# The first batch of the layer-0 experts gated and scattered inside attention, its results loaded and normed inside the tiles

**Profile.** The page is one execution under the profiler, slowest core; times in us unless marked ns, Lnnn a source line. Parts: engine busy times, 40 slices in busy tenths (PEclk is TensorE's granted clock), DMA queues, the critical chain, the costliest instruction groups (busy, mean ns, idle before and its releaser), DMA issues.

```text
span 996.7 us, 21767 instructions
## 1 busy us (share of the span) xinstructions
PE 890.4 (89%) x7984; PEld 444.7 (45%) x7984; DVE 806.9 (81%) x1676; ACT 610.7 (61%) x932; POOL 452.7 (45%) x716
## 2 busy tenths in 40 slices
PE   4779999999999999994958899999999999997983
PEld 2322222222222222684955455555555555553982
DVE  6689999999999993453665888899899998986575
ACT  7557777777777778521326466565666666654941
POOL 3042010000000004034541399997878787786594
PEclk9779999999999999956988999999999999999997
DMA  3335822020111000502227111110000000001113
GB/s 88 102 88 123 147 67 64 11 72 27 47 49 59 2 1 3 170 22 62 65 86 203 36 33 36 36 31 23 29 22 29 23 28 23 24 23 33 38 42 104
DMA packets 71148, 54.12 MB, mean 54 GB/s; under 512 B 8931, under 2 KB 65235, under 8 KB 71043
## 3 DMA queue, kind: packets, MB, share of 16 engines
q1 hardware_dynamic: 67971, 47.25, 17.5%
q0 software_dynamic: 3072, 5.48, 1.8%
HBM read 38.73 MB, written 13.69 MB: 53 GB/s over the span
## 4 chain that ended last, share of the span: by engine, by line
PE 66%; POOL 11%; DVE 9%; issue 6%; ACT 4%; DMA 2%; POOLq 1%; SPq 1%; DVEq 0%; ACTq 0%
PE ps L1295 12%; PE ps L1278 11%; PE ps L1623 9%; PE ps L1245 8%; PE ps L1586 8%; PE ps L1599 3%; PE ps L1574 3%; POOL m_tokens_sorted L635 2%; PE ps L1460 2%; DVE mx_halves L1806 2%; PE ps L1607 2%; PE ps L1470 2%; POOL arena L802 1%; DVE z_and_den L2082 1%; POOL arena L784 1%
## 5 line engine op out<-in xcount | busy, mean ns | idle before, releaser
L1806 DVE TENSOR_REDUCE mx_halves<-ps 128x1 f32<-128x512 f32 x512 | 328.5, 686 | 21.9 <-PE ps L1245 18.3
L999 ACT ACTIVATE arena<-ps 128x1024 f32<-128x1024 f32 x256 | 248.1, 1021 | 87.8 <-PE ps L1278 87.6
L2045 DVE TENSOR_REDUCE key_max<-ps 128x64 f32<-128x1024 f32 x128 | 156.5, 1224 | 26.7 <-PE ps L1586 20.4
L1295 PE MATMUL ps<-arena 128*32 128x512 f32 x1024 | 137.1, 607 | 0.6 <-ACT arena L999 0.6
L1116 ACT ACTIVATE arena<-ps 128x1024 f32<-128x1024 f32 x128 | 131.1, 1024 | 9.3 <-PE ps L1607 7.5
L1278 PE MATMUL ps<-arena 123*128 123x512 bf16 x512 | 135.7, 386 | 0.3
L1586 PE MATMUL ps<-arena 64*128 64x256 f32 x1024 | 132.0, 377 | 1.1 <-POOL arena L784 1.0
L1125 ACT ACTIVATE xnT_and_red<-ps 128x256 f32<-128x256 f32 x128 | 49.2, 384 | 130.1 <-DVE xnT_and_red L2074 125.0
L709 POOL CAST max_parts<-neg_max 128x16 bf16<-128x16 f32 x16 | 3.1, 193 | 266.2 <-DVE neg_max L1795 266.2
L1245 PE MATMUL ps<-arena 48*128 48x512 bf16 x512 | 101.6, 396 | 13.6 <-DVE mx_halves L1806 11.0
L1586 PEld LDWEIGHTS ps<-arena 64*128 64x128 f32 x1024 | 97.8, 187 | 10.3 <-ACT arena L1108 2.4
(11 more groups left out here) (296 smaller groups left out, 1296.4 us busy)
## 6 DMA issues: line engine op xcount, KB each, us to landing
arena<-v_padded SPq DMA_DIRECT2D x128, 64.0 KB
arena<-in_L_ffn_w SPq DMA_DIRECT2D x2, 2048.0 KB, 9.4
arena<-in_L_ffn_w SPq DMA_DIRECT2D x16, 256.0 KB, 5.9
m_tokens_sorted<-xnT_and_red SPq DMA_DIRECT2D x2, 1548.0 KB, 16.3
arena<-m_tokens_sorted SPq DMA_DIRECT2D x48, 64.5 KB, 1.9
arena<-q_parts SPq DMA_DIRECT2D x32, 96.0 KB
arena<-q_parts SPq DMA_DIRECT2D x80, 32.0 KB
arena<-k_parts SPq DMA_DIRECT2D x24, 96.0 KB
```

What stands on the lines that cost most here:

```text
L999: act.activation(probs[:, k % 2, 2 * pair:2 * pair + 2, :], ps[:, 2 * pair:2 * pair + 2, :], ACT.Exp, scale=SCALE) \
L1295: mm = pe.matmul(ps[32 * h:32 * h + 32, YB, :], Vg[:, G % RING, m, h, :], probs[:, n % 2, h, :], start=m == 0, stop=m == MT - 1)
L1806: dve.tensor_reduce(mxh[:, X % 2, i % 2, i // 2:i // 2 + 1], ps[:, ring_bank(r), :], AX, ALU.max, negate=True).then_inc(sem("ring_taken"), 1)
L2045: dve.tensor_reduce(cmax[:, n % 2].rearrange("p (g s) -> p g s", s=TB), ps[:, t:t + 2, :].rearrange("p a (g s j) -> p (a g) s j", s=TB, j= ...
```

**Timings so far.**

| what | value |
|---|---|
| median of three | 1000.66 us (995.77 to 1001.08) |
| the profiled execution | 998.48 us, span 996.7 us |
| busy over the span | PE 890.4, DVE 806.9, ACT 610.7, POOL 452.7 us |
| granted TensorE clock | mean 0.948 of full (2.4 GHz); 0.50 (1.2 GHz) from 430 to 460 us, and from 520 to 530 us |
| attention's last steps | to about 408 us |
| turning, gate, slots, scatter, splat | about 408 to 461 us |
| the 24 expert tiles | about 461 to 511 us |
| results loaded, norm, layer-1 products | about 511 to 556 us |

**Reference program.**

```python
def layernorm(x): return (x - mean(x)) * rsqrt(var(x) + 1e-5)
# layer 0; xn is the normed x
y = xn + msa(layernorm(xn)) @ w_proj            # 16 heads of 8, softmax over all 1024 tokens
h = layernorm(y)
e = argmax(h @ gate_w + gate_b)                 # one expert of 8 for each token
moe = gelu(h @ w1[e]) @ w2[e]
x = x + splat_attention(xn) + y + moe
# layer 1; again from the normed x: products with Wq, Wk, Wkp, Wv, a second gate, the windows, the experts
```

**Modification.** The banks, semaphores and tile counts of the first batch (token tiles 0 to 7) are split off from the second. PE gets ten pieces of the first batch's turning, projection and gate, one after each of attention steps 118 to 127; DVE does its divisions, residual, norm and copies, POOL its inverse root. The slots are made in two runs: the first batch fills its own tiles (at most 15), the second batch fills what is left free in them and then tiles of its own; there are still 24, and the tiles begin when both are scattered. Beside the tiles DVE adds the other parts of x in 16 pieces (beside tiles 0 to 15) and the first batch's results (beside 19 and 20); ACT takes over the weight copies from tile 16 on. Behind the tiles the first batch is ready for its norm, and only the second batch's results are still to be added. Declarations, the banks and the second run's slot arithmetic (second_slots, 8 small steps beside those of the first) are left out here.

```diff
-RUN = {"m0": 1, "m1": 2}
+RUN = {"m0": 2, "m1": 3}
+LAYER = {"m0": 1, "m1": 2}
 CONSTS = 5
 LOOP_FROM = {"m0": 4, "m1": 10}
 PROJECT_FROM = 4
+M0_BY_ACT = 16
+FIRST_RUN_TILES = 15
+RESULTS_AT = 19
...
                     sp.wait_ge(sem(f"tile_ys_stored{u % ER}"), (turn * (XR // ER) + (u - XR) // ER + 1) * 16)
                 load(xs[:, u % XR, :], xs_d[tag][bass.ds((turn * XR + u - n0) * P, P), :], f"tile_xs_in{u % XR}")
-            sp.wait_ge(sem("scattered"), RUN[tag] * 16 * NT)
+            sp.wait_ge(sem("scattered"), LAYER[tag] * 16 * NT)
             for u in range(XR):
                 load_tile(n0 // XR, u)
             for turn in range(n0 // XR, (n0 + MTILES) // XR - 1):
                 for u in range(XR):
                     load_tile(turn, XR + u)
-            for s in range(ER):
-                sp.wait_ge(sem(f"tile_ys_stored{s}"), (n0 + MTILES) // ER * 16)
+                if c == 0 and tag == "m0":
+                    for s in range(ER):
+                        sp.wait_ge(sem(f"tile_ys_stored{s}"), FIRST_RUN_TILES // ER * 16)
+                if c == (QH if tag == "m0" else 0):
+                    for s in range(ER):
+                        sp.wait_ge(sem(f"tile_ys_stored{s}"), (n0 + MTILES) // ER * 16)
...
+                if n == MTILES - 3:
+                    L = lnb[:, 0]
+                    pool.wait_ge(sem("ln_var"), B + 2)
+                    chain(pool.tensor_scalar(L[:, 3], L[:, 3], 1.0 / D, LN_EPS, ALU.mult, ALU.add), st)
+                    chain(pool.tensor_tensor(L[:, 6], L[:, 3], minus_half[:, 0:MT], ALU.pow), st)
+                    pool.tensor_tensor(L[:, 1], L[:, 0], L[:, 6], ALU.mult).then_inc(sem("ln_scale"), 1)
...
-        scatter_ready("m0")
-        for t in range(NT):
-            scatter("m0", tmp_rows, t)
+        lo = slice(0, MT)
+        pool.wait_ge(sem("h2_var"), 1)
+        chain(pool.tensor_scalar(col[:, 3, lo], col[:, 3, lo], 1.0 / D, LN_EPS, ALU.mult, ALU.add), st)
+        chain(pool.tensor_tensor(col[:, 3, lo], col[:, 3, lo], minus_half[:, lo], ALU.pow), st)
+        pool.tensor_tensor(col[:, 1, lo], col[:, 0, lo], col[:, 3, lo], ALU.mult).then_inc(sem("h2_scale"), 1)
+        for b in range(B):
+            scatter_ready("m0", b)
+            for t in range(b * MT, (b + 1) * MT):
+                scatter("m0", tmp_rows, t)
         send_results("m0")
-        pool.wait_ge(sem("xn1_ready"), 1)
+        pool.wait_ge(sem("xn1_ready"), B)
...
+                k = turn * XR + u + 1
+                if tag == "m0" and M0_BY_ACT <= k < n0 + MTILES:
+                    if k == M0_BY_ACT:
+                        act.wait_ge(sem("tile_w_ready"), k)
+                    act.wait_ge(sem("tile_xsT_in_psum"), k + 1)
+                    late_weights.weights(k // XR, k % XR)
...
-        roots1(0)
         norm1(0)
         setup_act("x", 0)
         setup_act("x", 1)
         for k in range(VPB):
             take_v1(k)
+        for s in range(ER):
+            act.wait_ge(sem(f"tile_ys_stored{s}"), MTILES // ER * 16)
         setup_act("Wkp", 0)
         setup_act("Wk", 0)
+        setup_act("Wq", 0)
+        act.activation(warm[:], eps[:], ACT.Sqrt)
         roots1(1)
         norm1(1)
-        setup_act("Wq", 0)
...
+        def turn_y(lo, hi):
+            for t in range(lo, hi):
+                if t == 2:
+                    pe.wait_ge(sem("gate_sums_ready"), 2)
+                if t == 0:
+                    pe.wait_ge(sem("y_taken"), NG * QH)
+                back = 3 if t < MT else 4
+                if t % MT >= back:
+                    pe.wait_ge(sem("quotients"), t - back + 1)
+                for g in range(NG):
+                    m = pe.transpose(ps[:, y_bank(t), g * P:(g + 1) * P], Yraw[g][:, t * P:(t + 1) * P], ident[:])
+                m.then_inc(sem("y_tok_in_psum"), 1)
+        def turn_quotients(c):
+            pe.wait_ge(sem("quotients"), max(4 * c + 4, MT if c else 6))
+            for t in range(4 * c, 4 * c + 4):
+                m = pe.transpose(ps[:, YT_BANK[c], (t % 4) * P:(t % 4 + 1) * P], tmp_tok[:, t, :], ident[:])
+            m.then_inc(sem("yT_in_psum"), 1)
+        def project_y(c):
+            pe.wait_ge(sem("yT_ready"), c + 1)
+            pe.wait_ge(sem("quotients"), MT if c < QH else NT)
+            for t in range(4 * c, 4 * c + 4):
+                m = pe.matmul(ps[:, PROJ_BANK[c], (t % 4) * D:(t % 4 + 1) * D], hT[:, t * P:(t + 1) * P], wproj[:],
+                              start=True, stop=True)
+            m.then_inc(sem("proj_in_psum"), 1)
+        def turn_msa(c):
+            pe.wait_ge(sem("msa_done"), c + 1)
+            pe.wait_ge(sem("yT_ready"), QH if c < QH else NCH)
+            for t in range(4 * c, 4 * c + 4):
+                m = pe.transpose(ps[:, MSA_BANK[c], (t % 4) * P:(t % 4 + 1) * P], moe_tok[:, t, :], ident[:])
+            m.then_inc(sem("msaT_in_psum"), 1)
+        def gate(c):
+            pe.wait_ge(sem("msaT_ready"), c + 1)
+            for t in range(4 * c, 4 * c + 4):
+                m = pe.matmul(ps[:, GATE_BANK[c // QH], t * E:(t + 1) * E], hT[:, t * P:(t + 1) * P], gate_wb[:, 0:E],
+                              start=True, stop=True)
+            if c % QH == QH - 1:
+                m.then_inc(sem("gate_in_psum"), 1)
+        def route_counts(tag, bank, lo, n):
+            pe.wait_ge(sem("chosen"), RUN[tag] if tag == "m1" else lo // MT + 1)
+            pe.matmul(ps[:, bank, 0:n * E], earlier[:], chosen[:, lo:lo + n].rearrange("p t e -> p (t e)"),
+                      start=True, stop=False, skip_group_check=True)
+            for t in range(n):
+                m = pe.matmul(ps[:, bank, (t + 1) * E:(n + 1) * E], ones_bf[:],
+                              chosen[:, lo + t, :].unsqueeze(1).broadcast_to([P, n - t, E]),
+                              start=False, stop=t == n - 1, skip_group_check=True)
+            m.then_inc(sem("counts_in_psum"), 1)
+        def first_batch(k):
+            if k == 0:
+                sum_gate()
+                turn_y(0, 2)
+            elif k == 1:
+                turn_y(2, 5)
+            elif k == 2:
+                turn_y(5, MT)
+            elif k in (3, 4):
+                turn_quotients(k - 3)
+            elif k in (5, 6):
+                project_y(k - 5)
+            elif k == 7:
+                turn_msa(0)
+            elif k == 8:
+                turn_msa(1)
+                gate(0)
+            elif k == 9:
+                gate(1)
...
+                first_batch(n - (HALVES - 1) * MT + 2)
         pe.wait_ge(sem("y_taken"), GROUPS * QH)
         pe.wait_ge(sem("scores_taken"), GROUPS * STEPS * 2)
-        pe.wait_ge(sem("w_in"), 6 * 16)
-        pe.wait_ge(sem("gate_sums_ready"), 1)
-        pe.wait_ge(sem("ring_taken"), turn_place(HALVES - 1) + 1)
-        pe.matmul(ps[:, 4, 0:2 * E], ones[:], gate_wb[:], start=True, stop=True).then_inc(sem("gate_sums_in_psum"), 1)
-        for t in range(NT):
-            if t >= 4:
-                pe.wait_ge(sem("quotients"), t - 3)
-            for g in range(NG):
-                m = pe.transpose(ps[:, t % 4, g * P:(g + 1) * P], Yraw[g][:, t * P:(t + 1) * P], ident[:])
-            m.then_inc(sem("y_tok_in_psum"), 1)
-        for t in range(NT):
-            if t % 4 == 0:
-                pe.wait_ge(sem("quotients"), t + 4)
-            if t == 0:
-                pe.wait_ge(sem("gate_sums_ready"), 2)
-            m = pe.transpose(ps[:, 4 + t // 4, (t % 4) * P:(t % 4 + 1) * P], tmp_tok[:, t, :], ident[:])
-            if t % 4 == 3:
-                m.then_inc(sem("yT_in_psum"), 1)
-        for t in range(NT):
-            if t % 4 == 0:
-                pe.wait_ge(sem("yT_ready"), t // 4 + 1)
-            m = pe.matmul(ps[:, t // 4, (t % 4) * D:(t % 4 + 1) * D], hT[:, t * P:(t + 1) * P], wproj[:],
-                          start=True, stop=True)
-            if t % 4 == 3:
-                m.then_inc(sem("proj_in_psum"), 1)
...
-        turn_msa(0)
-        turn_msa(1)
-        gate(0)
+        turn_y(MT, NT)
+        route_counts("m0", COUNT_BANK[0], 0, MT)
+        for c in range(QH, NCH):
+            turn_quotients(c)
+        for c in range(QH, NCH):
+            project_y(c)
         turn_msa(2)
-        gate(1)
         turn_msa(3)
         gate(2)
         gate(3)
+        pe.wait_ge(sem("slots_ready"), 1)
...
+        quotients_of(0)
+        turned("yT_in_psum", YT_BANK, "yT_ready")
+        residuals(0)
+        ln_stats(moe_tok, lo=0, hi=MT, done="h2_var")
+        turned("msaT_in_psum", MSA_BANK, "msaT_ready")
+        dve.wait_ge(sem("h2_scale"), 1)
+        gate_logits(0)
+        for t in range(MT):
+            last = dve.tensor_scalar(tmp_tok[:, t, :], moe_tok[:, t, :], col[:, 0, t:t + 1], col[:, 3, t:t + 1],
+                                     ALU.add, ALU.mult)
+            if t % 4 == 3:
+                last.then_inc(sem("h2_ready"), 1)
+        quotients_of(1)
+        route_slots("m0", COUNT_BANK[0], MT)
+        residuals(1)
```

(186 more changed lines are left out.)

99 lines of the change are left out of this document (32 added, 67 removed).

**Predicted.** The prediction took two stretches where TensorE waits for a serial chain, before and behind the expert tiles, as what the change shortens: 1000.7 - 3.5 + 2 - 8 = 991 us, range 983 to 999 us.

**After the run.** Faster: a run takes 1.3% less time than it did.

The changed kernel takes 990.46 us, median of seven (984.82 to 991.46), against 1000.66 us before; the ratio is 0.9873, with a 95% interval of 0.9845 to 0.9902. The profiled execution took 990.46 us, its span is 988.7 us, 8.0 less than the 996.7 before. To split these 8 us the spans are cut at events that both kernels have. The timeline of each kernel has them; columns are start, us, engine, line, operation, in brackets the idle time before it.

A forecast was written before the change was run, and what follows sets the result against it.

The forecast's parts named there:

- both stretches: Attention to expert tiles, and tiles to layer 1: TensorE waits for a serial chain; claimed gains 3.5 and 8 us.
- the second stretch: From last rows sent (511.00 us) to second batch normed (535.97): PE has little to do; gain 8 us.
- Attention would end about 8 us later: Last attention steps: PE busy 9.79 of 10 us, so some 9 us of first-batch work isn't hidden there.
- The second batch's slots would come 4 to 6 us later than all slots did: Behind attention: divisions wait behind the first batch's norm on DVE, eight small slot steps are new; 4 to 6 us later.
- The splat products would become the limit, near 457 us: Before the first tile: splat products start behind the second batch's counts, end near 457 us and become the limit.
- The tiles would cost 2 us: Expert tiles: PE full, DVE busy 6.52 of 10 us; added pieces and weight look-up waits make steps late, 2 us.
- The tail would gain 8 us: Behind the tiles: first batch's products fill the wait, second batch's norm about 9.5 us earlier, some lost to DVE copies.
- the first gain: Between attention and the expert tiles: a gain of 3.5 us.
- the cost: In the expert tiles: a cost of 2 us.
- the second gain: Between the tiles and layer 1: a gain of 8 us.

**Why the prediction was right, and where it was off.**

The main cause: two serial stretches got shorter, the one between attention and the expert tiles and the one between the tiles and layer 1's windows. Counted from an early mark that the changed execution reached 2.44 us late (POOL's second store of attention maxima), the expert tiles began 6.5 us earlier (attention ended 7.64 us later, 14.14 us less lay behind it), and layer 1's windows came another 7.3 us earlier behind the tiles, at a price of 2.8 us in the tiles. With the first batch's matmuls moved behind attention alone the kernel took 995.78 us, with the results put back behind the tiles alone 995.67, with both 1002.31, against 990.46 changed and 1000.66 before. The forecast of 991 us and its direction held. Its picture of both stretches as time in which TensorE has little to do was too simple: before, TensorE was busy 37.4 of the 52.6 us from attention's end to the first tile, the splat products at the lower clock among them, and 10.7 of the 25.0 us in the part of the second stretch that the forecast looked at. The terms, one by one:

**Attention would end about 8 us later, because the added matmuls are not hidden.** It did, by 7.64 us. TensorE was busy 9.79 of 10 us there before and 10.00 after; ACT's share fell from 9.44 to 6.49. With the pieces moved behind attention the stage was back at 321.02 us. Work for a full engine is moved, not hidden. What is hidden is everything between those matmuls: with the pieces behind attention the choice of experts came 17.6 us after its end, in place they came 1.5 us after it. So the 7.64 us bought 16.7 (38.41 against 55.07 us to the first tile); with the results behind the tiles in both kernels it was 14.8 (38.41 against 53.16), and the lower clock in the kernels with the pieces behind attention has a part in either figure.

**The second batch's slots would come 4 to 6 us later than all slots did.** This is the term that was mis-sized most. Counted from the same early mark, the second batch's scatter began 1.1 us later (440.75 less 89.65 is 351.10 us, before 437.17 less 87.21 is 349.96). In its place the traces show shorter small operations: with eight tiles instead of sixteen DVE's steps on the routing table took 0.22 us instead of 0.29, PE needed half the projections and gate products, and ACT applied the norm while DVE went on to choose the experts. Added slot steps of 0.15 to 0.23 us each took back part of it. The last scatter began 9.2 us earlier (359.99 against 369.17 us).

**The splat products would become the limit, near 457 us.** They did, and began 0.75 us behind the second batch's counts (436.89 after 436.14 us), as was said. But the first tile was turned at 456.72 us in an execution that ran 2.44 us late, so at 454.3 on the clock of the kernel before; attention and this stretch together gained 6.5 us, not 3.5. It was the limit by about 2.8 us only: with 14 of the 16 splat products left out the start came 2.39 us earlier, then about level with the arrival of the rows, while the same cut in the kernel before moved it by 0.14 us.

**The tiles would cost 2 us, through the added pieces beside them and the waits of the weight look-up.** They cost 2.8 by the marks, and little of it there. The sixteen pieces beside tiles 0 to 15 were free: from tile 3 to tile 16 thirteen steps took 25.06 us, before 25.36, although DVE's busy time went from 6.52 to 8.34 us in 10. The weight look-up cost 0.35 us once: the wait ahead of the first weight copy was 1.07 us instead of 0.72, and the second step took 3.60 to 3.61 us in five profiles of the changed tiles, 3.24 to 3.25 in two of the old. What else the first three steps took more (7.37 us in all instead of 6.73) goes with the clock and not with the change: with the old tiles behind a shortened splat they took 7.99 us, and there the clock rose from 0.50 some 9 us behind the first tile, against 5 before and 6 in the changed kernel. The cost proper is at the end. The last seven steps took 15.79 us instead of 13.51, and 14.32 with the results put back: so about 1.5 us is two additions and their statistics, which stand ahead of the next tile's turned copy on DVE, and the other 0.8 us begins where ACT takes over the copies of the weights, though no run takes those out alone. These lines of the timeline of the changed kernel show the first kind (us, engine, line):

```profile
502.75 0.87 DVE L2092 BATCH_NORM_STATS2 stats<-x_tok 128x6 f32<-128x128 f32 x4
...
504.39 0.40 DVE L2075 TENSOR_SCALAR arena<-ps,col_L_ffn_ln_w,col_L_ffn_ln_b 128x128 f32<-128x128 f32 x1
504.71 0.28 DVE L2072 TENSOR_SCALAR arena<-ps 128x128 f32<-128x128 f32 x1
504.94 0.30 PE L1516 MATMUL ps<-ident,arena 128*128 128x128 f32 x1 [0.73 <-DVE arena L2075]
```

PE waits 0.73 us for a copy (L2075) that DVE could begin only when the statistics were through. A burst of some 2.4 us on DVE (502.03 to 504.48 us) reaches PE; sixteen pieces of 0.41 us don't.

**The tail would gain 8 us: the first batch's products fill the wait for the last rows, and the second batch's norm comes about 9.5 us earlier.** The norm came 8.7 us earlier (13.8 us behind the last copy of results instead of 22.5), and the stage took 36.85 us instead of 44.16. The 1.2 us of two copies that DVE makes ahead of that norm were seen. In its old form the stage varied from 41.66 to 46.34 us over four profiles, in the new form from 36.70 to 36.85 over three. The old form was shortest where the granted clock was 1.00 in the last 20 us before the first window product, and longest where it was 0.83; at about the same clock in both forms (0.83 and 0.81) the new one took 8.0 us less, 36.70 against 44.71 us. So the 8 us is right for that case, and the gain of one execution is anywhere from 5 to 9.5 us, depending on the clock. Part of the price was not foreseen: POOL's power took 1.69 us and sits in front of the first batch's norm, since POOL starts it behind the third last scatter.

The forecast sum of -9.5 us so stands against -10.4 us by the marks, with the first gain too small by 3 us, the cost too small by 0.8, the second gain too large by 0.7, and 0.6 us in the rest. That the sum comes so near is in part luck: the terms missed in both directions, and the marks are those of one execution of each kernel. Not shown is where the rest of the interval goes: the ratio says 12.7 us, the medians 10.2.

**What to carry to other kernels.**

Filling the steps of a loop whose matmul engine is full pays for the chain between the matmuls, not for the matmuls: count what you add to the loop and what of the serial chain disappears behind it, here 7.6 us for some 15 to 17. Before counting on an earlier chain, look for the one beside it that will end last next, and size the gain by that one. Work put beside a paced pipeline was free here in pieces that fit into the helper's slack per step, and was paid for when a burst stood in front of the copy that the pipeline needed next. And before the stages of two single profiles are set against each other, compare their granted clocks: the same stage in its old form took 41.7 to 46.3 us.

**What the runs showed of the hardware.**

The 2.44 us by which the changed execution was late arose in the first 90 us. The windows view, same columns, of the kernel before, then of the changed one, then of the one with the shortened splat:

```profile
30.00:40.00 10.00, 7.75 (x32) 3.24 (x32) 5.27 (x9) 4.00 (x8) 0.00 (x0) 0.83 0.20 64
```

```profile
30.00:40.00 10.00, 8.16 (x25) 4.04 (x26) 5.05 (x8) 3.77 (x7) 0.00 (x0) 0.64 0.22 69
```

```profile
30.00:40.00 10.00, 6.83 (x35) 3.13 (x34) 7.18 (x12) 6.20 (x13) 0.00 (x0) 1.00 0.22 68
```

The granted clock there was 0.83, 0.64 and 1.00, in a part that the change leaves as it was, and the second store of maxima came at 87.21, 89.65 and 85.01 us. The Trainium skill, "TensorE: Matmul & The Clock Gate", section "Part 1: The HAM clock gate", says that the point at which the clock rises depends on the phase of the gate at the start and so varies from run to run. The traces agree that it varies: seven profiles differ in the granted clock from 20 to 80 us and have 4.6 us between the earliest and the latest mark. That the phase is the reason no trace here shows. Behind that mark attention is steady: up to its last copy it took 328.65 to 328.66 us in three kernels with the pieces inside and 321.02 to 321.22 in four without. A comparison of single profiles has to start behind such a stretch, and to look at the clock again in each later stretch where TensorE pauses: behind the tiles it stood at 0.81 to 1.00 over the last 20 us before the first window product.

POOL's power of 8 columns took 1.69 us, ACT's root of the same 8 columns 0.30 us in the kernel with the results put back, where its table was loaded ahead.
